# Expert-weight bounds of a fused GNN and mixture-of-experts kernel: sums of absolute values on ACT in the prologue, in place of maxima on DVE in the router stage

## What was changed

The expert weights are loaded a second time, early: sixteen transfers of 256 KB, issued behind the write of the edge table, into `wpass`, the first part of the arena, which the features and the turned counts use later. ACT takes from them, after its row statistics, the sum of absolute values of each partition's row (512 values) for each expert and matrix, and writes the sixteen sums to `emax`. The two reductions on DVE (largest absolute value over `wf`) are gone. TensorE turns `emax` ahead of the first chunk's row transposes instead of behind the second chunk's. The waits for the late load `wf` go to the engines that split the weights.

```diff
+        wpass = arena[:, 0:2 * NE * 2 * KD * D].bitcast(F32).rearrange("p (e o w) -> p e o w", e=NE, o=2)
@@ sync (SP)
             sp.dma_start(tab[EP:TAB].rearrange("(p c) -> p c", p=1), padrow[:]).then_inc(s_table, 16)
 
+            for o, dram in enumerate((w1, w2)):
+                for e in range(NE):
+                    sp.dma_start(wpass[:, e, o, :].rearrange("p (k c) -> p k c", k=KD),
+                                 dram[e, :, :].rearrange("(k p) c -> p k c", p=P)).then_inc(s_wpass, 16)
+
             sp.wait_ge(s_rounds, 1)
@@ scalar (ACT)
+            act.wait_ge(s_wpass, 16 * 2 * NE)
+            for o in range(2):
+                for x in range(NE):
+                    act.activation(wpass[:, x, o, :], wpass[:, x, o, :], ACT.Abs,
+                                   accum_out=emax[:, 0, o * NE + x:o * NE + x + 1]).then_inc(s_emax, 1)
             act.wait_ge(s_sum, 2 * NT + 6)
             act.activation(lt1[:], lt2[:], ACT.Copy, scale=1.0 / D, bias=EPS).then_inc(s_var, 1)
@@ first_parts (ACT)
                     act.wait_ge(s_es, 1)
+                    act.wait_ge(s_ew, 16 * 2 * NE)
@@ second_parts (DVE)
+                    dve.wait_ge(s_ew, 16 * 2 * NE)
                     dve.wait_ge(s_whi, n + 1)
@@ vector (DVE)
-            def largest_weights():
-                dve.wait_ge(s_ew, 16 * 2 * NE)
-                for o in range(2):
-                    last = dve.tensor_reduce(emax[:, 0, o * NE:(o + 1) * NE], wf[:, :, o, :], AXX, ALU.max,
-                                             apply_absolute_value=True)
-                last.then_inc(s_emax, 1)
...
             normalise_chunk(1)
-            largest_weights()
             weight_powers()
@@ tensor (PE)
+            pe.wait_ge(s_emax, 2 * NE)
+            mm(bank[6][0:2 * NE, 0:P], emax[:, 0, :], identf[:], start=True, stop=True).then_inc(s_erow, 1)
             turn_rows(0)
             route(0)
             turn_rows(1)
-            pe.wait_ge(s_emax, 1)
-            mm(bank[6][0:2 * NE, 0:P], emax[:, 0, :], identf[:], start=True, stop=True).then_inc(s_erow, 1)
             pe.wait_ge(s_epow, 1)
```

More of the change, by code:

```diff
@@ L365, in gnn_moe @@
         s_ew = sem("expert_weights_loaded")
-        s_emax = sem("largest_expert_weights_ready")
+        s_emax = sem("expert_weight_sums_ready")
+        s_wpass = sem("expert_weights_loaded_early")
         s_erow = sem("largest_expert_weights_in_psum")
```

## The computation

```python
edge_index = stack([src, dst])                        # 3125 nodes, 53125 edges, 256 features
x = x + gnn(layernorm(x), W, edge_index)              # h = x @ W.T; sum over edges of rs[src]*rs[dst]*h[dst]
x = x + moe(layernorm(x), router_w, w1, b1, w2, b2)

def moe(tokens, ...):                                 # 8 experts, top 2, D = 256
    probs = softmax(tokens @ router_w.T)
    rw, re = top_k(probs, 2);  rw = rw / rw.sum(-1)
    out = tokens
    for e in range(8):
        h = gelu(tokens @ w1[e] + b1[e])
        out = out + combine[:, e] * (h @ w2[e] + b2[e])
    return out
```

## Baseline

| | before |
|---|---|
| time, median of 3 (lowest to highest) | 557.83 us (557.57 to 558.0) |
| profiled execution | 558.0 us, span 556.1 us |
| mean granted TensorE clock | 0.818 of full speed |
| PE / PEld busy | 390.3 / 328.8 us (70% / 59%) |
| DVE busy | 413.2 us (74%) |
| ACT busy | 247.0 us (44%) |
| POOL busy | 173.1 us (31%) |
| chain that ended last, by engine | PE 56%, DVE 23%, DMA 6%, issue 6%, ACT 4% |
| chain that ended last, `emax` line (L1156) | DVE 2% |

### One profiled run, no edit

How to read it: one execution, slowest core, us unless ns; L and a number is a source line. 1 busy time by engine, 2 the same in 40 slices (tenths; PEclk the granted TensorE clock), 3 DMA queues, 4 the chain that set the end, 5 groups by cost and what they waited for, 6 DMA issues and landing times.

```text
span 556.1 us, 12450 instructions
## 1 busy us (share of the span) xinstructions
PE 390.3 (70%) x3866; PEld 328.8 (59%) x3866; DVE 413.2 (74%) x928; ACT 247.0 (44%) x627; POOL 173.1 (31%) x213
## 2 busy tenths in 40 slices
PE   2254999457899999999999655440049999999200
PEld 1153877345799999999988544440037777777100
DVE  3999966699799999999557888669954555455196
ACT  0791079348455555555300222471036676767100
POOL 4135036540000000000000105776707788555300
PEclk9999589756799999999999655555559999999755
DMA  6301000047776765746690301222537668775396
GB/s 205 101 22 31 1 1 0 11 102 166 119 162 93 151 122 95 146 96 144 119 302 3 96 1 67 107 99 84 183 58 121 135 144 152 146 137 101 121 392 215
DMA packets 141510, 63.26 MB, mean 114 GB/s; under 512 B 122426, under 2 KB 134400, under 8 KB 141324
## 3 DMA queue, kind: packets, MB, share of 16 engines
q1 hardware_dynamic: 131660, 48.33, 38.4%
q0 software_dynamic: 5760, 14.14, 8.0%
q10 hardware_dynamic: 4032, 0.03, 0.7%
HBM read 16.99 MB, written 18.76 MB: 64 GB/s over the span
## 4 chain that ended last, share of the span: by engine, by line
PE 56%; DVE 23%; DMA 6%; issue 6%; ACT 4%; POOL 2%; SPq 2%; POOLq 0%; ACTq 0%; DVEq 0%
PE bank L1379 25%; PE bank L1492 8%; PE bank L1504 7%; PE bank L1397 5%; PE bank L1365 4%; DMA arena<-arena 3%; PE bank L1333 3%; DVE X L1288 2%; DVE X L1290 2%; DVE second L894 2%; DVE emax L1156 2%; PE bank L1355 1%; POOL dispatched_rows L676 1%; PE bank L1437 1%; ACT arena L750 1%
## 5 line engine op out<-in xcount | busy, mean ns | idle before, releaser
L1379 PE MATMUL bank<-arena 128*128 128x256 f16 x1250 | 150.2, 274 | 1.5 <-DMA arena<-arena 1.5
L1379 PEld LDWEIGHTS bank<-arena 128*128 128x128 f16 x1250 | 118.7, 98 | 15.0 <-issue 1.8
L750 ACT ACTIVATE arena<-bank 128x400 f16<-128x400 f32 x200 | 88.3, 507 | 82.4 <-PE bank L1397 75.8
L1492 PE MATMUL bank<-arena 128*128 128x128 f16 x672 | 62.3, 230 | 27.2 <-DMA arena<-dispatched_rows 24.5
L1043 DVE SCALAR_TENSOR_TENSOR X<-bank,rsdown,X 128x256 f32<-128x256 f32 x125 | 58.1, 481 | 31.1 <-PE bank L1379 31.1
L1492 PEld LDWEIGHTS bank<-arena 128*128 x672 | 49.6, 100 | 40.0 <-issue 29.6
L685 POOL DMA_INDIRECT expert_rows<-arena x56 | 56.9, 1016 | 44.7 <-DVE arena L1269 33.7
L1397 PE MATMUL bank<-second,arena 128*128 128x100 f16 x800 | 58.0, 224 | 16.4 <-DVE second L1034 12.7
L1260 DVE SCALAR_TENSOR_TENSOR arena<-arena 128x256 f16<-128x256 f32 x56 | 27.7, 494 | 48.5 <-ACT arena L821 45.1
L676 POOL DMA_INDIRECT dispatched_rows<-arena x50 | 49.8, 995 | 43.9 <-DVE arena L1143 27.4
L1397 PEld LDWEIGHTS bank<-second,arena 128*128 128x128 f16 x800 | 50.2, 106 | 21.6 <-ACT arena L750 10.5
(11 more groups left out here) (275 smaller groups left out, 514.9 us busy)
## 6 DMA issues: line engine op xcount, KB each, us to landing
arena<-expert_rows SPq DMA_DIRECT2D x5, 1280.0 KB, 12.2
second<-in_L_ffn_w SPq DMA_DIRECT2D x16, 256.0 KB, 4.0
X<-in_x SPq DMA_DIRECT2D x4, 768.0 KB
out<-X SPq DMA_DIRECT2D x4, 640.0 KB
dispatched_rows<-arena SPq DMA_DIRECT2D x9, 130.0 KB
arena<-in_L_ffn_b SPq DMA_DIRECT2D x1, 1024.0 KB, 5.4
arena<-dispatched_rows SPq DMA_TRANSPOSE x56, 3.1
expert_rows<-arena POOLq DMA_INDIRECT x56, 3.1
```

Of the source, the lines that this page charges most:

```text
L750: act.activation(CNT[:, t % 2, :].rearrange("p (a d) -> p a d", a=NT)[:, :, g * SD:(g + 1) * SD], bank[g % CB][:, 0:NT * SD].rearrange("p ...
L1379: last = mm(half_slot(n), AT[:, d % (2 * BT), c * BT + q, :], H[:, s, d, :], start=(j == 0 and s == 0), stop=(j == BT - 1 and s == 1))
L1492: last = mm(bank[j % HB][:, f * P:(f + 1) * P], wparts[:, bass.ds(expert[j], 1), 0, sw, k * D + f * P:k * D + (f + 1) * P].rearrange("p e ...
```

## A guess before measuring

The prediction took DVE's router-stage chain as the bound, until ACT's chain ends last. With the prologue work covered, 557.8 - 6.4 = 551.4 us; it predicted 551.5 us, range 549.6 to 553.8.

## On the chip

New time over old: 0.991, so faster.

| | before | after |
|---|---|---|
| time, median (lowest to highest), 5 executions each | 557.88 us (557.57 to 558.36) | 553.2 us (551.41 to 553.82) |
| ratio after to before | | 0.991, 95% interval 0.9893 to 0.9928 |
| profiled execution | 558.0 us, span 556.1 us | 553.2 us, span 551.5 us |
| DVE busy, ACT busy | 413.2, 247.0 us | 405.8, 256.6 us |
| first pick starts, behind the end of the round (POOL's `done`) | 329.99 - 308.19 = 21.80 us | 324.65 - 309.27 = 15.38 us |

The account below looks back on a forecast made before the run.

Parts of the forecast that it names:

- The cap at 6.4 of 8.7 us: Router stage: DVE loses 8.74 us of reductions, but ACT's copies, table load and exponentials end last, leaving 6.4 us.
- That deleting DVE's work brings this gain: Router stage: removing DVE's two reductions, 8.74 us, lets picking begin at about 323.6 instead of 329.99, 6.4 us less.
- fit on DVE before that moment: Router stage: nine small powers-of-two steps and the second row parts finish on DVE before picking can begin, about 323.6 us.
- The prologue is free: Prologue: ACT's sums, at most 16 us, fit in 28.0 us idle; the 4.2 MB load ends near 36 us, in time.
- The allowance of 0 to 2 us for them: Prologue: delay allowed for the seven gathers of first chunks beside the added load, 0 to 2 us, most likely nothing.
- The whole rest should move forward by the same amount, with TensorE's clock levels moving along: After the router stage: picks, scatters, tile list and expert tiles hang on its chain, so all come 6.4 us sooner.

Follow-up runs that it names:

- the prologue part alone: The kernel before plus the early load and ACT's sixteen sums, with DVE's two reductions left where they were: 559.42 us against 559.38, ratio 1.0003.

## Review

### Why the prediction was right, and where its sizes were off

The main cause of the measured gain (553.2 us against 557.88) is in the router stage: the first pick starts 15.38 us behind the end of the GNN stage, against 21.80 before, 6.4 us less. With the router part of the change alone (emax a constant, no early load, no sums) the kernel took 552.5 us against 559.38, ratio 0.9887 (0.9865 to 0.9909); with the prologue part alone 559.42 against 559.38, ratio 1.0003 (0.9991 to 1.0016). Two edits make the gain together: DVE's reductions of 8.74 us are gone, and the 0.6 us matmul that turns `emax` (the bounds on the expert weights, which the powers of two are made from) stands ahead of the row transposes in TensorE's program.

**The cap at 6.4 of 8.7 us: right.** The prediction said that the two reductions of 8.74 us on DVE go away but that ACT's copies, table load (1.28 us) and first exponentials then end last, at 6.4 us. The trace after has DVE idle 0.84 us for ACT just before the pick. With a tiny exponential placed in ACT's idle time, so that the table was loaded there, the pick started another 0.9 us sooner (14.44 us behind the end of the GNN stage) and followed DVE's powers. The Trainium skill, "ScalarE: Activation LUTs", section "What ACT_TABLE_LOAD costs", gives about 1283 ns for the load and about 1380 ns for a drain, some 2.66 us per switch. The trace agrees with the first figure only: the load starts at 323.08, 0.01 us behind the copies' end, and the exponential at 324.38, so the switch cost 1.30 us here.

**That deleting DVE's work brings this gain: right in sum, incomplete in cause.** The prediction let the powers-of-two steps "fit on DVE before that moment" and gave no term to the matmul that turns `emax`. Half of the gain at the first pick hangs on it. With this matmul put back behind the second chunk's transposes and everything else changed, DVE idled 6.17 us for it, the pick started 18.63 us behind the end of the GNN stage and the kernel took 557.07 us, against 553.3 for the changed kernel and 558.85 before. With one of two reductions left and the matmul in its old place, some 4.3 us of DVE work taken away (8.74 - 4.42) brought only 3.2 us at the first pick, since DVE then waited 1.84 us for the same matmul, 0.70 before. The 4.4 us expected of that kernel overlooked this wait. The early sums are what allows the move: the matmul can stand ahead of the first transposes only because `emax` is ready long before.

**The prologue is free: right.** The sum had at most 16 us of ACT work in 28.0 us of idle time, and a load that ends near 36 us. The sums took 9.8 us, ACT still waited 19.7 us for the degrees, and the load was over by 30 us, with 331 to 364 GB/s moved in all. The seven gathers went out at the same times (24.5 to 33.4 us). The allowance of 0 to 2 us for them was not used. So it was in part luck that 553.2 us lies in the range: its upper end, 553.8 us, left room for late gathers, and what used the room were two losses to which the prediction had given no term.

**"The whole rest should move forward by the same amount, with TensorE's clock levels moving along": this step failed.** It is the one that put the likeliest time at 551.5 where 553.2 was measured. In the first pair of profiles the pick was 6.4 us nearer to the end of the GNN stage but that end was 1.08 us later (309.27 against 308.19), and 0.7 us more went in the expert stage (from its first to its last GELU 103.7 us against 103.0): 6.4 - 1.1 - 0.7 = 4.6, the difference of the spans.

The first piece goes with the clock. TensorE's granted clock does not move along with the work: behind the router stage it rose at 418.8 us before and at 409.9 us after, 8.9 us sooner, though the work was only 5.3 us sooner. In the prologue and the GNN stage its changes stood later by 1.4 us each: the rise near 75 us at 74.0 before and 75.4 after, the fall near 105 us at 104.8 and 106.2, the rise near 146 us at 145.7 and 147.1. The matmuls, first before and then after:

```profile
46.84 2.71 PE L1333 MATMUL bank<-second 128*64 128x50 f16 x80
...
113.96 1.51 PE L1397 MATMUL bank<-second,arena 128*128 128x100 f16 x16 [8.17 <-DVE second L1034]
...
142.14 2.31 PE L1379 MATMUL bank<-arena 128*128 128x256 f16 x10 [1.54 <-DMA arena<-arena]
...
146.77 1.25 PE L1379 MATMUL bank<-arena 128*128 128x256 f16 x10
```

```profile
46.91 3.20 PE L1339 MATMUL bank<-second 128*64 128x50 f16 x80
...
114.44 1.51 PE L1403 MATMUL bank<-second,arena 128*128 128x100 f16 x16 [8.16 <-DVE second L1047]
...
142.92 2.31 PE L1385 MATMUL bank<-arena 128*128 128x256 f16 x10 [1.91 <-DMA arena<-arena]
...
147.85 1.25 PE L1385 MATMUL bank<-arena 128*128 128x256 f16 x10
```

The two kernels stand within 0.1 us of each other at 46.9 us, behind the whole added load. The same eighty matmuls then took 0.5 us more. Over eight traces of this kernel and its variants they took 2.71, 2.73, 3.08, 3.15, 3.20, 3.20, 3.32 and 3.37 us, in the very order in which the clock rose near 146 us; the rows give the granted clock as full there in all of them, so that a slower clock is the likely reason and not shown. At 114 us the lag was 0.5 us, at 142 us 0.8 (a part of this a longer wait for a transfer, 1.91 us against 1.54), and behind the rise near 146 us 1.1. So 0.3 us were lost at that rise, and 0.8 ahead of it.

Over the same eight traces the end of the GNN stage went with the rise near 146 us (145.7 to 308.2, 145.8 to 308.4, 146.7 to 309.0, 147.5 to 309.4 us). The kernel with the whole added prologue work was the second earliest (308.38), and one without any of it among the latest (309.39), so the added load and sums are not the cause. What sets the moment of the rise is open. The Trainium skill, "TensorE: Matmul & The Clock Gate", section "What's actually happening", says that the window by which the clock is judged runs freely and does not start anew with a kernel, and that the point of change varies for this reason. The two traces of the changed kernel agree with it behind the router stage, where the clock rose at 409.9 us in one and 413.4 in the other; near 146 us both had it at 147.1. The early rises, 145.7 and 145.8 us, were those of the two kernels whose router stage is as before, and the six other traces were of kernels with the change to it or a part of it. So the changed program, though not its prologue, may itself move the rise; no second trace of the kernel before is there to tell.

The second piece goes with DVE's wait for the notes of the tiles (small transfers that say to which row a result goes). In the profile before it waited 1.7 us for them:

```profile
DVE arena L1253 <- DMA arena<-dispatched_rows: 1.7, 3, 0.6
```

in the profile after 4.5 us:

```profile
DVE arena L1259 <- DMA arena<-dispatched_rows: 4.5, 5, 1.8
```

and in that of the kernel with the matmul put back 6.1 us, where the stage was longest (104.4 us):

```profile
DVE arena L1259 <- DMA arena<-dispatched_rows: 6.1, 4, 2.2
```

(total us, times, longest.) The stage was 102.9 to 103.3 us long in the traces with 1.7 to 3.1 us of this wait, and 103.2 to 104.4 us in those with 3.9 to 6.1. The kernel with the matmul put back spent 1.4 us more in this stage than the kernel before, and it saved 1.8 us where 3.2 were expected. It is an agreement over eight traces; no run removed the wait. Ahead of these notes SyncE's queue issues the transfers of the rows, and in the profile after this queue (SPq) holds 10% of the chain that ended last, against 2% before:

```profile
PE 49%; DVE 20%; SPq 10%; issue 8%; DMA 6%; ACT 3%; POOL 2%; POOLq 0%; DVEq 0%; ACTq 0%
```

A batch of eight of its issues took 12.81 us there, against 11.56 before. In the second trace of the changed kernel it took 11.97 us, the queue holds 2% of the chain, and the stage was 103.2 us long. So a part of this loss was there in one execution of the kernel and not in the other.

**What stays open.** Whether the change loses a part of its 6.4 us for good. For it speak the two comparisons of the changed kernel, 0.991 (0.9893 to 0.9928) and 0.9904 (0.9887 to 0.9921), both below 6.4 us in their middle, and that all six traces of kernels with a changed router stage had a later rise near 146 us than the two without, and five of the six longer waits for notes (3.9 to 6.1 us against 1.7 and 3.1). Against it speaks the kernel with the router part alone (0.9887). The one with the table load ahead was at 0.9885, but that is 6.4 us where its pick was 7.4 us nearer (14.44 us against 21.80); its stage was short, 102.9 us with 2.1 us of waits, though it came earliest of all. A part of the first comparison's shortfall may lie in its reference: the kernel before gave 557.57 to 558.36 us in those five executions, but 557.26 to 560.53 us in twenty and 557.6 to 559.99 us in fourteen later ones on two chips, with medians of 559.38 and 558.85, while the changed kernel stayed at 553.2 and 553.3.

### What to carry to other kernels

When work is taken from an engine's chain, list what else must arrive before the next step, and where each of these stands in its own engine's program: here half of the gain of a deleted reduction hung on moving one 0.6 us matmul ahead in TensorE's order. The saving ends where the next chain ends last, which the rows before already showed (copies, table load, exponentials). And time a gain of 1% on more than one set of executions: single executions of the kernel before lay up to 3.3 us apart (557.26 to 560.53 us), and its median differed by 1.5 us between sets.

### What was not expected of the hardware

The clock's changes are not tied to the work: with TensorE's matmuls level within 0.2 us at 46.9 us, the rise near 146 us stood 1.8 us apart between the earliest and the latest trace, the changes near 75 and 105 us with it, and the stage ended 1.2 us apart, 160 us later. The read of ACT's accumulator hid in part in the instructions beside it: sixteen sums of 512 values started every 0.61 us, though sum and read are listed with 614 and 187 ns. And 4.2 MB more in rows of 1 KB were loaded beside the gathers, with 331 to 364 GB/s moved in all, without delaying their issue.
